# Building one-hot tiles with a per-partition scalar, and reading message weights from PSUM, in a graph network on one core

### What is the reference?

```python
def _gat_layer(x, src, dst, W, b, a, Wr):              # three times
    xl = (x @ W + b).reshape(-1, H, F)                 # H = 2, F = 64
    s = leaky_relu(xl[dst] + xl[src], 0.2)
    logits = einsum('ehf,hf->eh', s, a)
    ex = exp(logits - segment_max(logits, dst)[dst])
    alpha = ex / segment_sum(ex, dst)[dst]
    out = segment_sum(xl[src] * alpha[:, :, None], dst) + (x @ Wr)[:, None, :]
    return elu(out).mean(axis=1)

def _L1_gnn_ref(feat, weight, src, dst, etypes):       # once
    m = feat[src] @ weight[etypes]                     # a weight matrix per edge's type
    return segment_sum(m, dst)
```

### What was edited?

Both one-hot builders now issue four comparisons of 128 columns, each with one column of `place` as the scalar of its partition, in place of one comparison of 512 columns between two broadcast tensors. In the attention layers VectorE copies a batch's weights once into a bank of PSUM and reads the factors of the message from there, no longer from `msg` in SBUF; ScalarE still fills column 64 of `msg`. To free bank 7 for that, `ps_fall` and `ps_w` move into bank 6 beside `ps_hot`, with waits that keep their users apart, and the small exponential of `shrink` moves to the start of ScalarE's step. In the relation layer the four products of a step share one of four banks, and VectorE waits once for all four.

```diff
@@ -643,8 +643,9 @@
         ps_hot = banks[6][:, :].bitcast(BF16)[:, 0:GROUP * P]
         ps_rows = [banks[2 + i][0:1, P:P + 2 * HEADS * BATCH] for i in range(2)]
         ps_cols = [banks[2 + i][0:HEADS * BATCH, 2 * P:2 * P + 2] for i in range(2)]
-        ps_fall = banks[7][:, 0:HEADS]
-        ps_w = banks[7][:, P:P + HEADS * BATCH]
+        ps_fall = banks[6][:, 2 * P:2 * P + HEADS]
+        ps_w = banks[6][:, 3 * P:3 * P + HEADS * BATCH]
+        w_dve = banks[7][:, P:P + HEADS * BATCH]
         ps_hT = [banks[i][:, 0:P] for i in range(2)]
         ps_y = [banks[2 + i][:, 0:2 * (HF + D)].rearrange("p (a f) -> p a f", a=2) for i in range(2)]
@@ -662,7 +663,7 @@
         ahead_done, local_done, rows_ready, carry_set = sem("ahead_done"), sem("local_done"), sem("rows_ready"), sem("carry_set")
         carried_done, sides_done, kept, fall_step, fall_done = sem("carried_done"), sem("sides_done"), sem("kept"), sem("fall_step"), sem("fall_done")
         cols_ready, cols_taken, peak_step, below_done = sem("cols_ready"), sem("cols_taken"), sem("peak_step"), sem("below_done")
-        exp_done = sem("exp_done")
+        exp_done, weight_kept = sem("exp_done"), sem("weight_kept")
         w_ready, shrink_ready, shrunk = sem("w_ready"), sem("shrink_ready"), sem("shrunk")
         p_ready, msg_ready, s_ready, acc_done = sem("p_ready"), sem("msg_ready"), sem("s_ready"), sem("acc_done")
         fin, elu_in, elu_exp, node_done = sem("fin"), sem("elu_in"), sem("elu_exp"), sem("node_done")
@@ -884,6 +885,10 @@
                                                     start=(slot == 0), stop=(slot == BATCH - 1), **ONE)
                         last.then_inc(logits_ready, 1)
                     if stage(n, i, -1):
+                        if i % PER == REST_AT % PER and later(n, i, REST_AT):
+                            pe.wait_ge(shrink_ready, l * BATCHES + batch_of(n, i - REST_AT) + 1)
+                        if i % PER == MESSAGE % PER and later(n, i, MESSAGE):
+                            pe.wait_ge(exp_done, l * BATCHES + batch_of(n, i - MESSAGE) + 1)
                         turn_hot(n, i + 1, l)
                     if stage(n, i, MESSAGE):
@@ -914,8 +919,9 @@
                         for side in range(2):
                             nc.tensor.transpose(ps_cols[(i - CHAIN_AT) // PER % 2][:, side:side + 1], sides[:, side, :, :].rearrange("p h s -> p (h s)"), k["ident"][0:1, 0:1])
                         pe.wait_ge(fall_done, b + 1)
+                        if stage(n, i, -1):
+                            pe.wait_ge(hotT_ready, g + 2)
                         if later(n, i, CHAIN_AT + PER):
-                            pe.wait_ge(w_ready, b)
                             pe.wait_ge(exp_done, b)
                         nc.tensor.matmul(ps_fall, hot[0:1, first, :], fall[:, :], start=True, stop=True, **ONE).then_inc(cols_ready, 1)
                     if i % PER == REST_AT % PER and stage(n, i, REST_AT):
@@ -983,6 +991,13 @@
                 def step(n, i, l):
                     g = l * STEPS + n * RING + i
+                    if i % PER == REST_AT % PER and stage(n, i, REST_AT):
+
+                        b = l * BATCHES + batch_of(n, i - REST_AT)
+                        act.wait_ge(cols_ready, b + 1)
+                        if later(n, i, REST_AT + PER):
+                            act.wait_ge(shrunk, b)
+                        nc.scalar.activation(shrink[:, :], ps_fall, ACT.Exp).then_inc(shrink_ready, 1)
                     if stage(n, i, MESSAGE):
                         j = (i - MESSAGE) % RING
@@ -992,6 +1007,7 @@
                             act.wait_ge(w_ready, b + 1)
                             if later(n, i, MESSAGE + 2 * PER):
                                 act.wait_ge(p_ready, g - MESSAGE - PER)
+                                act.wait_ge(weight_kept, b - 1)
                             nc.scalar.activation(weight[:, j // PER % 2, :], ps_w, ACT.Exp).then_inc(exp_done, 1)
                         act.wait_ge(exp_done, b + 1)
                         if later(n, i, MESSAGE + 2):
@@ -1005,13 +1021,6 @@
                         if later(n, i, 2):
                             act.wait_ge(logits_ready, g - 1)
                         nc.scalar.activation(zl[:, i % 2, :], ps_z[i % 2], ACT.Copy, scale=0.2).then_inc(z02_ready, 1)
-                    if i % PER == REST_AT % PER and stage(n, i, REST_AT):
-
-                        b = l * BATCHES + batch_of(n, i - REST_AT)
-                        act.wait_ge(cols_ready, b + 1)
-                        if later(n, i, REST_AT + PER):
-                            act.wait_ge(shrunk, b)
-                        nc.scalar.activation(shrink[:, :], ps_fall, ACT.Exp).then_inc(shrink_ready, 1)
                     if stage(n, i, -1):
                         turned_hot(n, i + 1, l)
@@ -1053,9 +1062,10 @@
                     if later(n, i, RING):
                         dve.wait_ge(s_ready, l * STEPS + n * RING + (i - (RING - 1)))
                     j = i % RING
-                    place = e["place"][:, bass.ds(n * (RING * GROUP) + i * GROUP, GROUP)].unsqueeze(2).to_broadcast([P, GROUP, P])
-                    nc.vector.tensor_tensor(hot[:, j * GROUP:j * GROUP + GROUP, :], k["col"][:, :].unsqueeze(1).to_broadcast([P, GROUP, P]), place,
-                                            ALU.is_equal).then_inc(hot_ready, 1)
+                    for s in range(GROUP):
+                        place = e["place"][:, bass.ds(n * (RING * GROUP) + (i * GROUP + s), 1)]
+                        last = nc.vector.tensor_scalar(hot[:, j * GROUP + s, :], k["col"][:, :], place, None, ALU.is_equal)
+                    last.then_inc(hot_ready, 1)
                 def step(n, i, l):
                     g = l * STEPS + n * RING + i
@@ -1092,9 +1102,15 @@
                     def message():
                         j = (i - MESSAGE) % RING
+                        b = l * BATCHES + batch_of(n, i - MESSAGE)
+                        if j % PER == 0:
+                            dve.wait_ge(exp_done, b + 1)
+                            nc.vector.tensor_copy(w_dve, weight[:, j // PER % 2, :]).then_inc(weight_kept, 1)
+                        dve.wait_ge(weight_kept, b + 1)
+                        p = w_dve.rearrange("p (h s) -> p s h", h=HEADS)[:, j % PER * GROUP:j % PER * GROUP + GROUP, :]
                         dve.wait_ge(p_ready, g - (MESSAGE - 1))
                         nc.vector.tensor_tensor(msg[:, j % 2, :, :, 0:D], xs[:, j * GROUP:j * GROUP + GROUP, :].rearrange("p s (h f) -> p s h f", h=HEADS),
-                                                msg[:, j % 2, :, :, D:D + 1].to_broadcast([P, GROUP, HEADS, D]), ALU.mult).then_inc(msg_ready, 1)
+                                                p.unsqueeze(3).to_broadcast([P, GROUP, HEADS, D]), ALU.mult).then_inc(msg_ready, 1)
                     def scan_ahead():
@@ -1357,7 +1373,7 @@
         hot = sb("hot_r", [P, RING, GROUP, P])
         prod = sb("prod", [P, 2, 2, RELS * D])
         ps_hT = [banks[i][:, 0:P] for i in range(2)]
-        ps_s = [banks[i][:, 0:D] for i in range(8)]
+        ps_s = [banks[i][:, 0:GROUP * D].rearrange("p (s f) -> p s f", s=GROUP) for i in range(4)]
         weights_loaded, zeroed, zero_row, acc_clear = sem("rel_weights"), sem("rel_zeroed"), sem("rel_zero_row"), sem("acc_clear")
         hs_ready, hT_ps, hT_ready = t["hs_ready"], t["hT_ps"], t["hT_ready"]
@@ -1502,9 +1518,9 @@
                 pe.wait_ge(gathered[i], n * 64 + (GATHERED + 64))
                 for s in range(GROUP):
                     slot = i * GROUP + s
-                    if not (first and slot < 8):
-                        pe.wait_ge(acc_done, n * (RING * GROUP) + (slot - 7))
-                    nc.tensor.matmul(ps_s[slot % 8], hot[:, i, s, :], rows[:, slot, :], start=True, stop=True).then_inc(s_ready, 1)
+                    if s == 0 and not (first and i < 4):
+                        pe.wait_ge(acc_done, n * (RING * GROUP) + (slot - 3 * GROUP))
+                    nc.tensor.matmul(ps_s[i % 4][:, s, :], hot[:, i, s, :], rows[:, slot, :], start=True, stop=True).then_inc(s_ready, 1)
             for i in range(RING):
                 tiles(0, i, True)
@@ -1535,9 +1551,10 @@
             def one_hots(n, i, first):
                 if not first:
                     dve.wait_ge(s_ready, n * (RING * GROUP) + (i - RING + 1) * GROUP)
-                place = e["place"][:, bass.ds(n * (RING * GROUP) + i * GROUP, GROUP)].unsqueeze(2).to_broadcast([P, GROUP, P])
-                nc.vector.tensor_tensor(hot[:, i % RING, :, :], k["col"][:, :].unsqueeze(1).to_broadcast([P, GROUP, P]), place,
-                                        ALU.is_equal).then_inc(hot_ready, 1)
+                for s in range(GROUP):
+                    place = e["place"][:, bass.ds(n * (RING * GROUP) + (i * GROUP + s), 1)]
+                    last = nc.vector.tensor_scalar(hot[:, i % RING, s, :], k["col"][:, :], place, None, ALU.is_equal)
```

(6 more changed lines are left out.)

### What does the profiler show before the change?

How to read it: one execution, slowest core, us unless ns; L and a number is a source line. 1 busy time by engine, 2 the same in 40 slices (tenths; PEclk the granted TensorE clock), 3 DMA queues, 4 the chain that set the end, 5 groups by cost and what they waited for, 6 DMA issues and landing times. The chain is left out here.

```text
span 9861.0 us, 194492 instructions
## 1 busy us (share of the span) xinstructions
PE 6504.0 (66%) x46812; PEld 5442.8 (55%) x46812; DVE 5473.0 (56%) x15448; ACT 1992.0 (20%) x5161; POOL 6723.0 (68%) x6694
## 2 busy tenths in 40 slices
PE   4777777777677777777757777777774333333332
PEld 2666666666266666666626666666662333333332
DVE  2566666666356666666636666666666333333333
ACT  1222222222222222222222222222223000000000
POOL 1677777777077777777707777777760777777775
PEclk5899999999599999999959999999997555555555
DMA  2333333334133333333313333334435111111111
GB/s 80 101 102 104 102 103 102 102 103 101 28 106 102 103 103 103 103 102 103 91 38 102 104 103 103 103 102 104 104 81 199 49 26 26 26 26 26 26 26 32
DMA packets 1121371, 825.77 MB, mean 84 GB/s; under 512 B 302403, under 2 KB 1001077, under 8 KB 1120822
## 3 DMA queue, kind: packets, MB, share of 16 engines
q0 software_dynamic: 213920, 383.94, 16.9%
q1 hardware_dynamic: 891138, 432.10, 15.3%
q10 hardware_dynamic: 15764, 4.80, 0.2%
HBM read 740.04 MB, written 79.97 MB: 83 GB/s over the span
## 5 line engine op out<-in xcount | busy, mean ns | idle before, releaser
L802 POOL DMA_INDIRECT ring<-table,idx x4992 | 5064.1, 1014 | 2153.7 <-issue 1506.9
L1421 POOL DMA_INDIRECT rows<-rel_table,idx_r x1664 | 1631.1, 980 | 650.1 <-issue 506.4
L1086 DVE TENSOR_TENSOR acc<-acc,bank 128x130 f32 x4992 | 1412.6, 283 | 678.9 <-issue 296.1
L867 PE MATMUL bank<-ident,ring 128*128 128x128 f32 x4992 | 811.5, 287 | 1481.0 <-DMA ring<-table,idx 1240.0
L1090 DVE TENSOR_TENSOR zl<-bank,zl 128x512 f32<-128x512 f32 x1248 | 861.1, 690 | 1520.6 <-ACT zl L1007 1510.9
L1507 PE MATMUL bank<-rows,hot_r 128*128 128x64 f32 x3328 | 816.6, 427 | 1334.0 <-DMA rows<-rel_table,idx_r 1287.0
L1507 PEld LDWEIGHTS bank<-rows,hot_r 128*128 128x128 f32 x3328 | 740.9, 328 | 1410.4 <-issue 1410.4
L1007 ACT ACTIVATE zl<-bank 128x512 f32<-128x512 f32 x1248 | 745.3, 597 | 3730.9 <-PE bank L870 3714.5
L896 PE MATMUL bank<-msg,ring 128*128 128x130 f32 x9984 | 1438.7, 287 | 53.1 <-DVE acc L1086 51.6
L867 PEld LDWEIGHTS bank<-ident,ring 128*128 128x128 f32 x4992 | 540.0, 143 | 1596.3 <-issue 1546.6
L883 PE MATMUL bank<-zl,slide 128*32 128x128 f32 x9984 | 1404.3, 287 | 0.0
(11 more groups left out here) (189 smaller groups left out, 3861.9 us busy)
## 6 DMA issues: line engine op xcount, KB each, us to landing
xlw<-table SPq DMA_DIRECT2D x4992, 64.0 KB
ring<-table,idx POOLq DMA_INDIRECT x4992
rel_table<-prod SPq DMA_DIRECT2D x98, 512.0 KB, 3.3
rows<-rel_table,idx_r POOLq DMA_INDIRECT x1664
table<-xl SPq DMA_DIRECT2D x147, 128.0 KB, 1.8
mask_in<-masks SPq DMA_DIRECT2D x624, 24.1 KB
idx<-srcs SPq DMA_DIRECT2D x312, 8.0 KB
link_in<-chains SPq DMA_DIRECT2D x312, 0.5 KB
```

The lines of the kernel that those rows point to most:

```text
L802: nc.gpsimd.indirect_dma_start(xs[:, i * GROUP + s, :], None, table, bass.IndirectOffsetOnAxis(ap=idx[:, i * GROUP + s:i * GROUP + s + 1], ...
L867: nc.tensor.matmul(z[:, s * P:s * P + P], xs[:, i * GROUP + s, :], k["ident"][:, :], start=(s == 0), stop=False, is_transpose=True, **ONE)
L1086: nc.vector.tensor_tensor(a, a, ps_s[s // 2][:, s % 2, :, :].rearrange("p h f -> p (h f)"), ALU.add).then_inc(acc_done, 1)
L1421: nc.gpsimd.indirect_dma_start(rows[:, slot, :], None, rel_table, bass.IndirectOffsetOnAxis(ap=idx[:, slot:slot + 1], axis=0)).then_inc(ga ...
```

### How fast was the old version?

| | |
|---|---|
| time, median of 3 | 9860.1 us |
| profiled execution: time, span | 9862.83 us, 9861.0 us |
| granted TensorE clock, mean over the span | 0.82 |
| GpSimd busy | 6723.0 us (68%) |
| TensorE busy | 6504.0 us (66%) |
| VectorE busy | 5473.0 us (56%) |
| ScalarE busy | 1992.0 us (20%) |

### Faster or slower?

The edit saved 3.5% of the run time.

The changed kernel takes 9518.01 us (median of 4, 9516.98 to 9519.73) against 9865.76 us for the kernel before in the same comparison: a ratio of 0.9646, 95% interval 0.9629 to 0.9662, or 3.5% less. The profiled execution took 9516.98 us, its span is 9515.2 us, and the mean granted clock is 0.828.

A forecast was written before the change was run, and what follows sets the result against it. GpSimd's gathers were taken to set the pace of both gather loops. From 9860 us, 436 us of holding removed and 176 us given back by the four comparisons made 9600 us, range 9430 to 9790.

The forecast's parts named there:

- a shorter gather shortens the end one for one: Both gather loops: GpSimd sets the pace and hardly waits for data; 4992 gathers fill 6571 us, 1664 fill 2138 us.
- two SBUF inputs hold a gather near its start: Both gather loops: a multiplication of two SBUF tensors seems to hold GpSimd at the gather's start, 1.51 against 0.94 us.
- a gather of 1.51 us: Attention: began together with the message's multiplication and ended 0.83 us after it; an undisturbed gather takes 0.94 us.
- the message would lose most of its share: Attention: reading one message factor from PSUM should end most of its share of the holding; no separate size given.
- The mis-sized step: One-hot comparisons: the fast form also competes with GpSimd, about 0.106 us per step over 1664 steps, 176 us given back.
- the row named beside them: Give-back of the comparisons: the fast form on two columns averages 191 ns, cited as a sign of competing with GpSimd.
- The other part of the sum: Both gather loops: unheld gathers would save 369 us in attention and 67 us in the relation layer, 436 us.
- a floor of 940 ns: Both gather loops: the length of every gather if nothing held it, giving a kernel floor near 9425 us.
- The strongest way to the other side: Four comparisons shut GpSimd out 0.8 us in all 1664 steps: adds 1331 us less 436 us; chance of slower 0.13.
- they would last 0.7 to 0.9 us together: One-hot comparisons: four of 128 columns at about two columns per ns, about what the single one took.
- The new waits: TensorE and ScalarE: their new waits end well before they are needed; no cost charged.

### Why was the prediction right, and where it missed?

**The main cause.** The kernel went from 9865.76 to 9518.01 us, and its span became 346 us shorter, because its indirect gathers, which GpSimd starts one after another in both gather loops, are hardly held any longer by VectorE operations that read two SBUF tensors; their busy time fell by 349 us. Held means that a gather that begins while such an operation runs lasts until 0.8 us after the operation's end. Most of it is the message's multiplication in attention: with only its factor read from SBUF again, the span grew by 264.6 us and the gathers' busy time by 265 us. The rest is the one-hot comparison, above all in the relation layer: with only the comparison whole and from SBUF again the span grew by 90.6 us, 66 us of it in the relation layer's gathers. With both undone it grew by 314.4 us, so the two shares overlap.

**That a shorter gather shortens the end one for one** held in every run. Against the changed kernel, the gathers' busy time moved by +265.2, +90.7, -46.2 and +317.7 us (message's factors from SBUF; comparison whole from SBUF; comparison whole with its column numbers in PSUM; message and comparison both from SBUF) and the span by +264.6, +90.6, -46.2 and +314.4 us.

**That two SBUF inputs hold a gather near its start** held, and the runs separate it from length and kind of operation. A comparison of 512 columns of 0.69 us, with both inputs in SBUF, made a gather that began 0.16 us into it take 1.35 us; with the column numbers in PSUM, the same comparison left a gather that began 0.22 us into it at 0.94 us. On which operations meet, the Trainium skill says as much on the page "SBUF — State Buffer", in "Who interferes with whom": a VectorE instruction with two SBUF inputs contends with a GpSimd instruction that reads SBUF. This case's trace agrees, with the 1.35 and 0.94 us above.

Held gathers of that comparison end 0.81 to 0.83 us after it, and an undisturbed gather lasts 0.94 us, so by this difference a gather gets about 0.1 us of its work done before it waits. What counts is whether the operation already runs when the gather begins. With the comparison whole and from SBUF, all 519 gathers at whose start it had run for at least 0.06 us, and ran for 0.2 us more, were held (1014 to 1449 ns); of the 1376 during which it began, none took more than 961 ns. That corrects a reading of the prediction, which put a gather of 1.51 us down to the message alone, though the message began 0.01 us after that gather. In the kernel before, where a message or comparison began within 0.3 us after a gather, and VectorE at the gather's start was idle or ran an operation with an input in PSUM, none of 547 gathers took more than 957 ns. Across the start of the gather of 1.51 us (3008.56) ran a `scalar_tensor_tensor` of the softmax, also with two SBUF tensors, and the message followed it without a gap:

```profile
3008.31 0.33 DVE L1166 SCALAR_TENSOR_TENSOR peak<-mask_in,side_cols,local 32x128 f32<-32x128 f32 x1
```

**That the message would lose most of its share** held: the gathers with the message running 0.11 us after their start, 777 before and 777 after, went from 1266 to 947 ns on average.

**The mis-sized step is what the four comparisons give back.** The prediction saw that a fast operation from SBUF might compete with GpSimd too, and charged 0.106 us per step, 176 us in all, so it forecast 9600 us where 9518.01 us came. Against a run with one whole comparison whose column numbers lie in PSUM, which does not hold gathers, the four cost 7 ns per attention gather and 6 ns per relation gather, together 46 us. The 0.106 us follow from no row; the row named beside them, a two-column tensor_scalar of 191 ns on average, tells of VectorE waiting, not of GpSimd waiting. Of that operation before, and of the gathers and attention's comparisons after, these are minimum, median and maximum ns:

```profile
L1155 DVE TENSOR_SCALAR fall<-fall x312: 156/157/421, 307.5 to 7366.7; 1x2 f32<-1x2 f32 x156
```

```profile
L803 POOL DMA_INDIRECT ring<-table,idx x4992: 941/947/1250, 269.5 to 7051.8; - x200
L1437 POOL DMA_INDIRECT rows<-rel_table,idx_r x1664: 941/947/1022, 7365.9 to 9450.5; - x185
```

```profile
L1067 DVE TENSOR_SCALAR ring<-col,place_all x4992: 266/281/527, 152.0 to 7049.1; 128x128 f32<-128x128 f32 x200
```

No gather of the relation layer was longer than 1022 ns, 81 ns over the shortest; in attention, where softmax operations with two SBUF tensors come close behind the comparisons, the longest took 1250 ns. A comparison could take 527 ns where the median is 281, and it is the gather that it waited for: the 479 comparisons of both loops that began 0.5 to 0.6 us after a gather's start took 435 ns in the median, the 1670 that began in its first 0.4 us took 279 and at most 288. That wait costs nothing that shows at the end: GpSimd waited 7.9 us for VectorE's messages after the change and 13.7 us before.

**The other part of the sum was a little too high.** The prediction took 436 us to be lost to holding in all, by a floor of 940 ns. With the comparison whole and its column numbers in PSUM, the fastest of the runs, the gathers took 948 and 943 ns on average, so some 45 us of that floor (8 ns x 4992 and 3 ns x 1664) no run recovered. More than half of it is no hold: the median gather took 944 ns there, and 4 ns on 6656 gathers are 27 us. The rest, some 18 us, lies in attention, where scalar_tensor_tensor and other operations of the softmax still read two SBUF tensors; no run isolates them. From the kernel before to that run the span fell by 392 us, and the four comparisons give 46 of them back. The forecast had 436 less 176: the larger error is in the give-back, and the error in the floor made up for a part of it by luck.

**The strongest way to the other side**, that the four comparisons shut GpSimd out for their whole 0.8 us even in the middle of a gather, did not happen: a gather that began in the midst of four of them, 0.86 us long together, took 0.96 us. That they would last 0.7 to 0.9 us together was right, at the upper end: 0.89 us on average in both loops, more than the 0.68 to 0.69 us of the single one; the pace that it was taken from, 1664 columns in 1027 ns, is 1.6 columns per ns and not two.

**The new waits** of TensorE and ScalarE, forecast to end early, cost nothing that shows: with message and comparison both undone but all waits and moved banks kept, the kernel took 9831.19 us, slightly under the kernel before at 9855.62 us in that comparison.

### What carries over to other kernels?

When GpSimd's own instruction stream sets the pace, look in the timeline for its instructions that are longer than the usual, and at what VectorE runs when they begin; the price of a VectorE operation may lie there and not in its own duration. Moving one of two inputs to PSUM removed that price here at the same VectorE time, and did so better for the comparison than a rewrite in short fast operations (9469.73 against 9518.01 us). The same operation costs by its phase: with both inputs in SBUF rather than one, the whole comparison cost 75 us more in 416 steps of the relation layer and 62 us more in 1248 steps of attention, so read in the stage in question which operation already runs when a gather begins.

### What was not expected of the hardware?

In the kernel before, a tensor_scalar ran 1664 columns in 1027 ns, where this tensor_tensor took 1893 ns:

```profile
L467 DVE TENSOR_TENSOR place<-node,w 128x1664 f32<-128x1664 f32 x1 | 1.9, 1893 | 0.0
```

The same form, in pieces of 128 columns, hardly held the gathers, though it read and wrote SBUF: 6 to 7 ns per gather on average. It gave way instead, by up to 246 ns (527 against a median of 281 ns), and mostly when it began 0.4 to 0.8 us after a gather's start. The Trainium skill, on the page "SBUF — State Buffer" in "Who interferes with whom", lets whichever of a VectorE operation in a two-port mode and a GpSimd one issues first hold the shared ports for its whole instruction. That the comparisons run in that mode is suggested by their pace and not shown. If they do, this case differs: the gather takes 940 ns, no comparison was delayed by more than about a quarter of that, and those that began in a gather's first 0.4 us were not delayed. The measurement decides for this kernel; one long operation in the fast form beside a gather was not run.
